# Router products from raw transposed rows and centred weights in a macaron block with top-1 experts

## What was changed

The transposed rows are the raw `x`, not the normalised `xn`. The router weights are centred once on the chip: a matmul with a matrix of 1/128 gives their column means, and VectorE subtracts them, so that the product with raw rows lacks only the factor `rstd`, which is multiplied in afterwards ahead of the bias. ScalarE now makes all four column copies of a pass first, and then the scaled rows and the high parts. In pass 0 the Newton steps for `rstd` are made once for all 16 row blocks (`WHOLE`), where they were made for two halves of 8.

```diff
--- before.py
+++ after.py
@@ -61,6 +61,8 @@
 
 
 DVE_ROWS = {(0, 1), (1, 0), (1, 1), (3, 1), (PASSES, 1)}
+
+WHOLE = {0}
 
 LOGITS_AT = 18
 LAST_BEFORE = 16
@@ -175,6 +177,7 @@
         softplus_arg, softplus_log = zip(*[two_over(xn[h][:]) for h in range(H)])
         zeta_exp, omega_sq = zip(*[two_over(y_tok[h]) for h in range(H)])
         decay = sb("decay", [P, BL, TH])
+        mean_of = decay[:, 0, :]
         ident = sb("ident", [P, P])
         ident16 = sb("ident16", [P, P], F16)
         ones = sb("ones", [P, P], BF16)
@@ -241,6 +244,7 @@
         shared_filled = sem("shared_filled")
         shared_drained = sems("shared_drained", 2)
         scale_ready = sems("scale_ready", PASSES + H)
+        wr_mean, wr_centred = sem("wr_mean"), sem("wr_centred")
         rows_by_act = sems("rows_by_act", PASSES + H)
         rows_by_dve = sems("rows_by_dve", PASSES + H)
         high_ready = sems("high_ready", PASSES)
@@ -279,6 +283,10 @@
             before = sum(((k, j) in DVE_ROWS) == by_dve for j in range(g // 2))
             engine.wait_ge((rows_by_dve if by_dve else rows_by_act)[k], 2 * before + g % 2 + 1)
 
+        def scaled(k, j):
+
+            return 1 if k in WHOLE else j + 1
+
         def experts_of_tiles(p, engine):
 
             loaded = {}
@@ -389,6 +397,7 @@
             pool.memset(ident[:], 0.0)
             pool.memset(ident16[:], 0.0)
             pool.memset(ones[:], 1.0)
+            pool.memset(mean_of, 1.0 / P)
             pool.memset(run_on[:], 1.0)
             pool.memset(ones8[:], 1.0)
             pool.memset(state[0][:, 0, :, :], 0.0)
@@ -496,27 +505,37 @@
                     pe.wait_ge(shared_drained[n % 2], n // 2)
                 return shared[n % 2]
 
-            def four_columns(use, h, k):
+            def centre_weights():
+
+                pe.wait_ge(small_loaded, 32)
+                pe.matmul(y_ps[0][:, 0:E], mean_of, wr[:], start=True, stop=True).then_inc(wr_mean, 1)
+
+            def four_columns(use, rows):
 
                 g = use[2]
-                wait_rows(pe, k, g)
                 bank = fill(use)
                 for j in range(4):
-                    ins = pe.transpose(bank[:, j * P:(j + 1) * P], xn[h][:, 4 * g + j, :], ident[:])
+                    ins = pe.transpose(bank[:, j * P:(j + 1) * P], rows[:, 4 * g + j, :], ident[:])
                 ins.then_inc(shared_filled, 1)
 
             def norm(p, g):
-                four_columns(("norm", p, g), p % H, p)
+                if p < H:
+                    pe.wait_ge(x_loaded[p][g], 16)
+                else:
+                    n = use_of[("post", p % H, g)]
+                    pe.wait_ge(shared_drained[n % 2], n // 2 + 1)
+                four_columns(("norm", p, g), x[p % H])
                 if g and p in LOGITS_IN:
                     four_logits(p, g - 1, h_ps[LOGITS_IN[p]])
 
             def columns(h, g):
-                four_columns(("columns", h, g), h, PASSES + h)
+                wait_rows(pe, PASSES + h, g)
+                four_columns(("columns", h, g), xn[h])
 
             def four_logits(p, g, bank):
 
                 if (p, g) == (0, 0):
-                    pe.wait_ge(small_loaded, 32)
+                    pe.wait_ge(wr_centred, 1)
                 k = use_of[("norm", p, g)]
                 pe.wait_ge(shared_drained[k % 2], k // 2 + 1)
                 for n in range(4 * g, 4 * g + 4):
@@ -666,6 +685,7 @@
                     ins.then_inc(shared_filled, 1)
 
             pe.wait_ge(consts_ready, 1)
+            centre_weights()
             for name, *what in ORDER:
                 if name != "gate":
                     {"norm": norm, "logits": logits, "rank": rank, "inverse": inverse,
@@ -700,7 +720,7 @@
 
             def normalise(h, k, j):
 
-                act.wait_ge(scale_ready[k], j + 1)
+                act.wait_ge(scale_ready[k], scaled(k, j))
                 for n in range(8 * j, 8 * j + 8):
                     ins = act.activation(xn[h][:, n, :], x[h][:, n, :], ACT.Identity, bias=shift[:, n:n + 1],
                                          scale=rstd[:, n:n + 1])
@@ -711,14 +731,17 @@
 
 
                 h = p % H
-                if g % 2 == 0 and (p, g // 2) not in DVE_ROWS:
-                    normalise(h, p, g // 2)
-                if p != 1:
-                    wait_rows(act, p, g)
-                    act.activation(xhl[h][:, 4 * g:4 * g + 4, 0, :], xn[h][:, 4 * g:4 * g + 4, :],
-                                   ACT.Copy, scale=X_SCALE).then_inc(high_ready[p], 1)
                 four_columns(("norm", p, g), h)
-                if p == 0 and g == G4 - 1:
+                if g < G4 - 1:
+                    return
+                for k in range(G4):
+                    if k % 2 == 0 and (p, k // 2) not in DVE_ROWS:
+                        normalise(h, p, k // 2)
+                    if p != 1:
+                        wait_rows(act, p, k)
+                        act.activation(xhl[h][:, 4 * k:4 * k + 4, 0, :], xn[h][:, 4 * k:4 * k + 4, :],
+                                       ACT.Copy, scale=X_SCALE).then_inc(high_ready[p], 1)
+                if p == 0:
                     act.wait_ge(w1_loaded, 16)
                     for e in range(E):
                         act.activation(w1[:, e, 0, :], w1_raw[:, e, :], ACT.Copy, scale=W_SCALE)\
@@ -888,9 +911,9 @@
                     yield from link(ins)
                     yield from link(dve.tensor_scalar(var[:, eight(j)], mv[:, eight(j), 1], EPS, None, ALU.add))
 
-                def deviation(j):
-
-                    v, r, a = var[:, eight(j)], rstd[:, eight(j)], newton[:, eight(j)]
+                def deviation(some):
+
+                    v, r, a = var[:, some], rstd[:, some], newton[:, some]
                     yield from link(dve.tensor_scalar(a.bitcast(I32), v.bitcast(I32), 1, None, ALU.logical_shift_right))
                     yield from link(dve.tensor_scalar(r.bitcast(I32), a.bitcast(I32), -1.0, float(RSQRT_BITS),
                                                       ALU.mult, ALU.add))
@@ -899,17 +922,22 @@
                         yield from link(dve.tensor_tensor(a, a, v, ALU.mult))
                         yield from link(dve.scalar_tensor_tensor(r, a, 1.5, r, ALU.add, ALU.mult))
 
-                    dve.scalar_tensor_tensor(shift[:, eight(j)], mv[:, eight(j), 0], -1.0, r, ALU.mult, ALU.mult)\
+                    dve.scalar_tensor_tensor(shift[:, some], mv[:, some, 0], -1.0, r, ALU.mult, ALU.mult)\
                        .then_inc(scale_ready[k], 1)
                     yield
 
+                if k in WHOLE:
+                    for j in range(2):
+                        yield from moments(j)
+                    yield from deviation(slice(0, NB))
+                    return
                 yield from moments(0)
                 if by_turns:
-                    yield from both(deviation(0), moments(1))
+                    yield from both(deviation(eight(0)), moments(1))
                 else:
-                    yield from deviation(0)
+                    yield from deviation(eight(0))
                     yield from moments(1)
-                yield from deviation(1)
+                yield from deviation(eight(1))
 
             def norm(p):
                 def rows(g):
@@ -924,7 +952,7 @@
 
                 assert (k, j) in DVE_ROWS
                 for n in range(8 * j, 8 * j + 8):
-                    dve.wait_ge(scale_ready[k], j + 1)
+                    dve.wait_ge(scale_ready[k], scaled(k, j))
                     ins = dve.tensor_scalar(xn[h][:, n, :], x[h][:, n, :], mv[:, n, 0:1], rstd[:, n:n + 1],
                                             ALU.subtract, ALU.mult)
                     if n % 4 == 3:
@@ -968,6 +996,7 @@
                 if p == 0:
                     dve.wait_ge(consts_ready, 1)
                     dve.wait_ge(small_loaded, 32)
+                dve.wait_ge(scale_ready[p], scaled(p, 1))
 
                 yield 8
                 use = ("logits", p)
@@ -977,13 +1006,14 @@
                 else:
                     bank = filled(use)
                 ins = dve.tensor_tensor(logit[:], bank[:, 0:NB * E].rearrange("p (n e) -> p n e", e=E),
-                                        br[:].broadcast_to([P, NB, E]), ALU.add)
+                                        rstd[:].rearrange("p (n o) -> p n o", o=1).broadcast_to([P, NB, E]), ALU.mult)
                 if p in LOGITS_IN:
                     yield from link(ins)
                 else:
                     drained(ins, use)
                     yield
                     own(use)
+                yield from link(dve.tensor_tensor(logit[:], logit[:], br[:].broadcast_to([P, NB, E]), ALU.add))
                 yield from link(dve.tensor_reduce(top[:, :, 0], logit[:], AX, ALU.max))
                 dve.tensor_tensor(logit[:], logit[:], top[:].broadcast_to([P, NB, E]), ALU.subtract)\
                    .then_inc(shifted[p], 1)
@@ -1231,6 +1261,11 @@
                 yield
```

(11 more changed lines are left out.)

## The program it belongs to

```python
def _layernorm(x, eps=1e-05):
    return (x - mean(x)) / sqrt(var(x) + eps)

def ffn(x):                          # E = 8 experts, D = 128, F = 512
    logits = x @ Wr + br
    idx = argmax(logits)
    gates = softmax(logits)[idx]
    # every token goes through its own expert
    return gates * (gelu(x @ W1[idx] + b1[idx]) @ W2[idx] + b2[idx])

x = x + 0.5 * ffn(_layernorm(x))
x = x + attn(_layernorm(x))          # a scan over 256 steps, state (16, 128)
x = x + 0.5 * ffn(_layernorm(x))
```

## The kernel as it stood

| | |
|---|---|
| time before, median of 3 | 431.28 us (431.11 to 434.15) |
| span of the profiled execution | 431.0 us |
| PE busy | 296.2 us (69%) |
| PEld busy | 241.5 us (56%) |
| DVE busy | 284.4 us (66%) |
| ACT busy | 217.7 us (51%) |
| POOL busy | 193.0 us (45%) |
| chain that ended last | PE 35%, DVE 31%, ACT 9%, issue 9%, POOL 8%, DMA 6% |

### Profiler output for the unedited kernel

One profiled execution on the slowest core, in us unless ns is written; L12 is line 12 of the kernel. 1 busy time (PEld: TensorE's weight loads), 2 busy tenths in 40 slices (PEclk: granted clock), 3 DMA queues, 4 the chain that ended last, 5 costly groups with the idle time before them and its releaser, 6 DMA issues.

```text
span 431.0 us, 9447 instructions
## 1 busy us (share of the span) xinstructions
PE 296.2 (69%) x2552; PEld 241.5 (56%) x2552; DVE 284.4 (66%) x1397; ACT 217.7 (51%) x617; POOL 193.0 (45%) x209
## 2 busy tenths in 40 slices
PE   0723988993977768950485378089997668988840
PEld 0722977982952457720234262058877667977730
DVE  4676683371846996889899988998539683326220
ACT  1741766461877956412650445036645855765620
POOL 2005677777670067532000000067774217778772
PEclk9999999896975999995598558569999979998995
DMA  6941125225110012130000030012124303255310
GB/s 214 419 143 28 48 52 148 53 46 148 43 53 12 3 44 50 40 110 1 0 1 0 2 97 1 0 39 56 54 52 137 105 10 108 75 170 151 73 42 0
DMA packets 27904, 30.46 MB, mean 71 GB/s; under 512 B 4414, under 2 KB 23104, under 8 KB 27600
## 3 DMA queue, kind: packets, MB, share of 16 engines
q1 hardware_dynamic: 21600, 16.74, 12.0%
q0 software_dynamic: 6256, 13.12, 11.7%
HBM read 17.98 MB, written 12.32 MB: 70 GB/s over the span
## 4 chain that ended last, share of the span: by engine, by line
PE 35%; DVE 31%; ACT 9%; issue 9%; POOL 8%; DMA 6%; DVEq 1%; ACTq 0%; POOLq 0%; SPq 0%
PE y_ps L603 12%; DVE state L1215 6%; DVE step_pf L1211 5%; PE h_ps L589 4%; POOL y_rows L446 3%; PE h_ps L591 3%; PE h_ps L590 3%; PE h_ps L523 3%; DMA xs<-x_rows,from_row 3%; DMA step_pf<-last_rows,from_row 3%; ACT xn L705 2%; PE shared L651 2%; POOL out L440 2%; DVE stats L880 2%; DVE x L1124 2%
## 5 line engine op out<-in xcount | busy, mean ns | idle before, releaser
L758 ACT ACTIVATE hT<-h_ps,b 128x128 f32<-128x128 f32 x368 | 104.9, 368 | 54.3 <-PE h_ps L591 53.0
L430 POOL DMA_INDIRECT xs<-x_rows,from_row x69 | 67.6, 980 | 137.6 <-DVE from_row L1053 117.2
L603 PE MATMUL y_ps<-w,hT 128*128 x736 | 108.2, 292 | 8.7 <-DVE xs L1115 4.2
L603 PEld LDWEIGHTS y_ps<-w,hT 128*128 128x128 f32 x736 | 93.3, 199 | 14.2 <-issue 11.5
L446 POOL DMA_INDIRECT y_rows<-xs,to_row x69 | 69.8, 1011 | 62.6 <-DVE xs L1115 44.2
L589 PE MATMUL h_ps<-xT,w 128*128 128x128 f16 x368 | 74.4, 229 | 8.1 <-ACT xT L748 7.0
L591 PE MATMUL h_ps<-xT,w 128*128 128x128 f16 x368 | 74.3, 229 | 0.0
L590 PE MATMUL h_ps<-xT,w 128*128 128x128 f16 x368 | 73.8, 228 | 0.0
L748 ACT ACTIVATE xT<-xT_ps 128x256 f16<-128x256 f16 x92 | 35.7, 391 | 39.4 <-PE xT_ps L576 39.0
L505 PE MATMUL shared<-ident,xn 128*128 128x128 f32 x96 | 22.2, 379 | 46.1 <-ACT xn L705 46.1
L1215 DVE TENSOR_REDUCE state<-step_pf 128x16 f32<-128x48 f32 x256 | 51.1, 199 | 3.8
(11 more groups left out here) (122 smaller groups left out, 462.7 us busy)
## 6 DMA issues: line engine op xcount, KB each, us to landing
x_rows<-xhl SPq DMA_DIRECT2D x12, 256.0 KB, 3.1
xhl<-y_rows SPq DMA_DIRECT2D x12, 256.0 KB, 3.4
x<-x_in SPq DMA_DIRECT2D x8, 256.0 KB, 7.7
step_pf<-w_in SPq DMA_DIRECT2D x1, 2048.0 KB, 10.1
w<-w_in SPq DMA_DIRECT2D x1, 2048.0 KB, 15.4
xs<-x_rows,from_row POOLq DMA_INDIRECT x69, 3.4
y_rows<-xs,to_row POOLq DMA_INDIRECT x69, 2.3
last_rows<-x SPq DMA_DIRECT2D x4, 256.0 KB, 2.9
```

The source lines that it names most:

```text
L430: pool.indirect_dma_start(out=to[:, i, :], out_offset=None, in_=rows, in_offset=bass.IndirectOffsetOnAxis(ap=from_row[p][:, i:i + 1], axis ...
L603: ins = pe.matmul(y_ps[i % 2][:, 0:D], hT[i % 2][:, c * P:(c + 1) * P], flat[:, bass.ds(e * F + c * D, D)], start=(c == 0), stop=(c == FC ...
L758: act.activation(hT[i % 2][:, c * P:(c + 1) * P], h_ps[i % 2][:, c * P:(c + 1) * P], ACT.Gelu, bias=b1[:, bass.ds(e * FC + c, 1)], scale=1 ...
```

## Timing with the edit

The kernel now needs 2.0% more time.

| | before | with the change |
|---|---|---|
| median of the timed runs | 432.71 us | 441.89 us (440.65 to 443.33) |
| ratio | | 1.0197, 95% interval 1.0135 to 1.026 |
| span of the profiled execution | 431.0 us | 441.5 us |

What follows compares the result with a forecast made beforehand. The prediction took a chain across engines, not a full engine, to bound the kernel where norms lead to routing. Its terms, -3 + 0.3 + 0.8 + 3.2 = +1.3 us, with a slight lean below, gave 431.8 us, range 427 to 436.

Steps and rivals of the forecast that it cites:

- the four norms: The row norm leading to a routing decision, once in each of the four expert passes; together forecast at +1.3 us.
- Pass 0: First expert pass: raw-row transposes need only loaded x, so the choice begins near 20.3 us; gain about 3 us.
- weights are centred near 8 us, last column copy near 14.2 us: First expert pass: transposes wait only for loaded x and centred weights, so the column copies end early.
- Pass 1: Second expert pass: transposes leave earlier, but the logits keep their place among the tiles; +0.3 us.
- Pass 2: Third expert pass, beside a full VectorE scan: scaling waits for four copies, stalling VectorE some 3 us; other stalls mostly go; +0.8 us.
- Pass 3: Fourth expert pass: copies and tile 17's activations precede scaling, low part ends at 344.5 us; +3.2 us, carried by serial gathers.
- the way to 426 us: Strongest faster case: the last pass's copies drain early, the third's stalls vanish; over 1% faster had chance 0.18.
- The lean below my own sum: Whole kernel: forecast set slightly below the +1.3 us sum, at 431.8 us, since earlier tiles may win a little back.

## Afterwards

### Why the prediction missed the loss

**The main cause of the measured outcome.** The change has ScalarE make all four column copies of a pass before it scales the first row. In passes 2 and 3 the float16 high parts that come from the scaled rows are what VectorE waits for next. With this order alone put back in these two passes, and everything else of the change kept, the kernel took 435.15 us, a ratio of 1.0001 (0.9968 to 1.0033) to the kernel before, against 441.89 us and 1.0197 with the whole change. VectorE's waits for high parts were 4.60 and 1.54 us in pass 2 and 5.43 us in pass 3 with the change, and 1.14 us and 2.2 us in all before. The profiles put the old order's gain at 4.5 us in pass 2 (36.45 to 31.94 us from the last Newton step to the index) and at 1.6 us in pass 3 (22.77 to 21.21 us). In pass 3 some 2 us stayed lost. My estimate is that 1.5 us of that comes from the last 16 router products, which ran at the lower clock and took 3.42 us where they took 1.91 us at 1.00 before; VectorE waited 1.62 us for them. Pass 2, 0.9 us faster than before, and an index of pass 0 that came 0.4 to 0.5 us earlier made up for most of it.

**Forecast: the four norms sum to +1.3 us, and 431.8 us is likeliest, in a range of 427 to 436.** The run took 441.89 us, outside of the range. The mechanism of passes 2 and 3 was named; two terms of the sum were wrong.

- **Pass 0, forecast -3 us, measured about +0.5 us.** (Three other kernels with the same pass 0 had its index at 34.02 to 34.55 us, 0.2 to 0.9 us earlier than before, so the measured term lies between a gain of 0.9 us and a loss of 0.6 us.) The step that failed is "weights are centred near 8 us, last column copy near 14.2 us". I looked at VectorE's stream and at x, not at when the last small load lands: the bias `br` landed at 9.73 us, TensorE's first matmul waited for it, and all transposes stood behind that matmul. The weights were centred at 10.49 us, the last copy ended at 17.90 us, and copies, scaling, high and low parts in a row ended at 24.1 us. With both small loads issued first, the last copy ended at 14.57 us, as forecast, the choice began at 21.74 us instead of 24.04 us, and the kernel took 439.61 us (ratio 1.0115). The batch of Newton steps had no part in the missed gain: with two halves again the choice began at 23.39 us, inside the 22.67 to 24.04 us of the kernels with the batch. Only with the small loads first did ScalarE wait for it, 0.92 us. The Trainium skill, TensorE: Matmul & The Clock Gate, section "Part 2: What happens when you issue a matmul", says that the matmuls themselves stay in program order and only weight loads are pulled ahead. The trace agrees: eight transposes started at 10.15 us, behind the blocked matmul, though VectorE had read the same x from 4.95 us on.
- **Pass 1, forecast +0.3 us.** Right as far as profiles can tell: the index of pass 1 came 63.45 us after that of pass 0, in the changed kernel as in the second profile of the kernel before. The first profile of that kernel had 61.83 us, so the term is smaller than the spread between executions.
- **Pass 2, forecast +0.8 us, measured +4.4 us at the choice and +3.6 us at the index.** The direction and the chain were right, the size was not. I let the fourth copy end some 3 us before the second half's last Newton step began (245.5 against 248.44 us in the first profile before); it ended 1.3 us after (253.55 against 252.26 us), so 4.2 us later than forecast, measured from that step. The forecast's working hid this: from 245.5 us, 3.2 us of scaling and 0.6 us for a high part lead to a first high part at 249.3 us and a VectorE stall of about 0.6 us, not to the 252.4 us and 3 us that it gave, so it was luck that the forecast stall came as near as it did. The copies take turns with TensorE's router products at the lower clock (0.50, 1.7 us for a group), and the first transposes wait for a bank that `post` held until 245.8 us. So the first wait was 4.60 us, not 3, and there was a second one of 1.54 us that I had not seen: the second half's scaling stands behind the first half's high parts. What the raw transposes give back here is small: before, VectorE also waited 0.58 us for the logits and 0.80 us for a projection. With the whole change both waits are gone, the second because VectorE comes later; with ScalarE's old order in passes 2 and 3 the first was gone and the second was 0.49 us.
- **Pass 3, forecast +3.2 us, measured +3.8 us at the index.** Right, with its parts: fourth copy, scaling, high parts, low parts, the issue gap (1.88 us), the choice. The fourth copy ended 4.35 us after the last Newton step had begun, against 4.4 us in the forecast, so the way to 426 us, copies that drain early enough to cost nothing, didn't open. The loss reached the end whole, since the span grew by 9.0 us where the index of pass 3 came 8.9 us later.
- **The rest.** Some 0.8 us arose between the index of pass 2 and the norm of pass 3 (+4.3 to +5.1 us). No experiment isolates it, and it is no more than executions differ by: this stretch took 52.54 and 52.84 us in the two profiles before and 52.44 to 53.53 us in the six of changed kernels.

The sum by measured terms is 0.5 + 3.6 + 0.8 + 3.8 = 8.7 us, against a span longer by 9.0 us. The lean below my own sum, for tiles that might win a little back, had nothing in the rows behind it.

### What to carry to other kernels

When a product is freed from an operand that comes late, look at who else uses that operand. Here the products left the norm's chain, but the scaled rows were needed just as urgently for the gathered copies, and an engine that serves both in a fixed order should serve first what the next engine needs first in its own order. VectorE made the low parts ahead of the choice, so it waited for the scaled rows while the logits lay ready: the products of pass 2 ended at 256.13 us and those of pass 3 at 347.48 us, the choices began at 265.41 and 354.57 us. With ScalarE's old order the kernel took the time of the one before. The other remedy, the choice ahead of the low parts in VectorE's stream, was not run, so whether the early logits can be turned into time stays open. A new first instruction in an in-order queue brings its own load onto the path of all behind it, so place its load as early as the instruction. And take a second profile of the old kernel before a difference between two single profiles is given a cause.

### What the runs showed of the hardware

- The same unchanged kernel showed a GpSimd gather of 0.98 us in one profile and 3.03 us in another, with the index of pass 1 at 61.83 and 63.45 us after that of pass 0. Of the six profiles of changed kernels, five had 3.03 us; the one in which VectorE made its high and low parts of pass 1 later had 0.97 us, and with one profile that can be chance.
- A small load issued behind four loads of 256 KB released TensorE at 8.37 to 9.73 us in five profiles; issued ahead of them, at 3.96 us. VectorE's first work on x then began at 6.24 us, where it began at 4.85 to 5.41 us in the seven other profiles.
- With ScalarE's old order in passes 2 and 3, TensorE's granted clock in pass 3 was 1.00 from 336 to 341 us and 0.52 on average from 341 to 347 us, after the engine had stood idle for 1.46 and 0.75 us, waiting for column copies; 16 small matmuls took 3.42 us, where they took 1.91 us at 1.00. That kernel still matched the time of the one before. In the kernel before, TensorE stood idle for 1.53 and 0.61 us in the same stage and the clock stayed at 1.00 until 343 us, so the idle time isn't shown to be the cause.
